# Audio tower on eight cores: gelu kept in PSUM in the tail, halo copies on ScalarE, and fill matmuls counted anew

## The edit

- In the tail (`n > STEPS`), gelu writes back into its E bank in place of the SBUF tile, and the high and low halves read it there. A later user of the bank waits for the low half and not for gelu alone.
- In the tail the halo copies of layers 3 and 4 run on ScalarE, ahead of the weight splits of their step, and no longer on VectorE.
- In step `STEPS + 1` the two transposing turns of group 3 stand ahead of the bias product and of the key and value product.
- The fill counts change; new are 5 fills ("layer 3 norm") and 3 fills after each unit of scores but the last (33 in all).

```diff
-FILL = {"layer 3 gelu": 8, "layer 4 norm": 6, "layer 4 gelu": 6, "layer 5 norm": 6, "layer 5 gelu": 6,
-        "layer 6 norm": 10, "layer 6 gelu": 2, "last norm": 12, "experts norm": 8, "experts input": 4}
+FILL = {"layer 3 norm": 5, "layer 3 gelu": 4, "layer 4 norm": 12, "layer 4 gelu": 9, "layer 5 norm": 11, "layer 5 gelu": 6,
+        "layer 6 norm": 13, "layer 6 gelu": 3, "last norm": 12, "scores": 3, "experts norm": 11, "experts input": 4}
...
+        def gelu_place(u, n):
+
+            return (E[BANK[u]] if n > STEPS else A[STAGE[u]])[:]
...
-                dst, src = act_cols(layer, 0, col, cols, s), A[STAGE[u]][:, c:c + cols]
+                dst, src = act_cols(layer, 0, col, cols, s), gelu_place(u, n)[:, c:c + cols]
...
-            (nc.vector if n > STEPS else nc.gpsimd).tensor_tensor(
-                H[layer][:, :, 0:1], H[layer][:, :, last:last + 1], zeros[:], ALU.add).then_inc(halo[layer], 1)
+            if n > STEPS:
+                ins = nc.scalar.activation(H[layer][:, :, 0:1], H[layer][:, :, last:last + 1], ACT.Copy)
+            else:
+                ins = nc.gpsimd.tensor_tensor(H[layer][:, :, 0:1], H[layer][:, :, last:last + 1], zeros[:], ALU.add)
+            ins.then_inc(halo[layer], 1)
...
-                ins = ops.tensor_tensor(act_cols(layer, 1, col, cols, s), A[STAGE[u]][:, c:c + cols],
+                ins = ops.tensor_tensor(act_cols(layer, 1, col, cols, s), gelu_place(u, n)[:, c:c + cols],
...
-                if prev:
-                    pe.wait_ge(gelu_done, in_order(prev[0], prev[1]))
+                if prev and in_order(*prev) > POOL_UNITS:
+                    wait_low(pe, *prev)
+                elif prev:
+                    pe.wait_ge(gelu_done, in_order(*prev))
...
             conv(G3, n, 0, 4)
+            turn(G3, 1, n)
             with_qkv(join_bias_q, PB1, PB2, slice(0, D))
-            turn(G3, 1, n)
             with_qkv(join_bias_kv, PB1, PB2, slice(D, 3 * D))
+            keep_busy(FILL["layer 3 norm"], E[0][:])
+            turn(G3, 0, n)
             with_qkv(join_kv, PT1, PT2, slice(D, 3 * D))
-            turn(G3, 0, n)
             keep_busy(FILL["layer 3 gelu"])
...
-                if UNITS[u] == (G3, 0):
-                    keep_halo(dve, 3, n, G3, half_count(G3, n, 1))
-                if UNITS[u] == (G3, 1):
-                    keep_halo(dve, 4, n, G3, half_count(G3, n, 1))
...
-                if prev:
+                if prev and n <= STEPS:
                     wait_low(act, prev[0], prev[1])
                 for layer, _, c, cols in unit_target(u, s):
-                    ins = nc.scalar.activation(A[STAGE[u]][:, c:c + cols], E[BANK[u]][:, c:c + cols], ACT.Gelu,
+                    ins = nc.scalar.activation(gelu_place(u, n)[:, c:c + cols], E[BANK[u]][:, c:c + cols], ACT.Gelu,
...
                         if n == STEPS + 1:
                             keep_projection()
+                            keep_halo(act, 3, n, G3, half_count(G3, n, 1))
+                        keep_halo(act, 4, n, G3, half_count(G3, n, 1))
                         split(n)
...
                 if n == MIX_AT:
                     mix(0)
+                else:
+                    keep_warm(FILL["scores"], 0 if n < QT_AT else 6)
```

More of the change, by code:

```diff
@@ L625, in with_qkv, with keep_busy @@
                 nc.tensor.matmul(dst, w2[:], wt["qkv2"][:, cols], start=False, stop=True).then_inc(qkv_made, 1)
-            def keep_busy(count):
+            def keep_busy(count, dst=Y[0][:, 0:4, :].rearrange("p t c -> p (t c)")):
                 for _ in range(count):
-                    nc.tensor.matmul(Y[0][:, 0:4, :].rearrange("p t c -> p (t c)"), WH[:, 0, :], WH[:, 0:COLS // CH, :].rearrange("p t c -> p (t c)"), start=True, stop=True)
+                    nc.tensor.matmul(dst, WH[:, 0, :], WH[:, 0:COLS // CH, :].rearrange("p t c -> p (t c)"), start=True, stop=True)
             n = STEPS + 1
@@ L1198, in _, with keep_warm @@
         def _(pe):
-            def keep_warm(count):
+            def keep_warm(count, bank=7):
                 for _ in range(count):
-                    nc.tensor.matmul(B[7][:], WH[:, 0, :], WH[:, 0:COLS // CH, :].rearrange("p t c -> p (t c)"), start=True, stop=True)
+                    nc.tensor.matmul(B[bank][:], WH[:, 0, :], WH[:, 0:COLS // CH, :].rearrange("p t c -> p (t c)"), start=True, stop=True)
             def turn(src, bank, width, sem_):
```

## What the kernel has to compute

```python
for w, g, b, s in zip(conv_ws, ln_gs, ln_bs, strides):   # 128 channels, strides 5 2 2 2 2 2 2
    h = gelu(layernorm(conv1d(h, w, s), g, b))
h = layernorm(h, fln_g, fln_b) @ proj_w + proj_b         # 192 columns
n = layernorm(h)
q, k, v = split_heads(n @ w_qkv.T)                       # 12 heads of 16
vn = v / norm(v)
out0 = softmax(q[:1] @ k.T * scale) @ v
out_vv = softmax(vn[1:] @ vn.T * scale) @ v
h = h + concat(out0, out_vv) @ w_proj.T + b_proj
n = layernorm(h)
h = h + sum_e(cw[e] * ((silu(n @ w1[e].T) * (n @ w3[e].T)) @ w2[e].T)) \
      + (silu(n @ sw1.T) * (n @ sw3.T)) @ sw2.T
```

## Baseline

| | us |
|---|---|
| median of 3 runs | 287.89 (287.8 to 287.93) |
| the profiled execution's own time | 288.76 |
| its span on the slowest core (core 5) | 286.8 |
| spans of all cores | 282.9 to 286.8 |
| granted clock, mean of each core | 0.953 to 0.970 |
| TensorE, VectorE, ScalarE, GpSimd busy | 243.5, 215.0, 152.7, 148.0 |

### Its profile

One profiled execution on the slowest core, in us unless ns is written; L12 is line 12 of the kernel. 1 busy time (PEld: TensorE's weight loads), 2 busy tenths in 40 slices (PEclk: granted clock), 3 DMA queues, 4 the chain that ended last, 5 costly groups with the idle time before them and its releaser, 6 DMA issues. The chain is left out here.

```text
span 286.8 us, 6963 instructions; the slowest of 8 cores (282.9 to 286.8 us)
## 1 busy us (share of the span) xinstructions
PE 243.5 (85%) x2596; PEld 182.4 (64%) x2596; DVE 215.0 (75%) x726; ACT 152.7 (53%) x277; POOL 148.0 (52%) x166
## 2 busy tenths in 40 slices
PE   1549977999999999889998997885789977989993
PEld 0213964889789889789888986542334746544552
DVE  2483574598898889889998998788577778268966
ACT  2037436939939858786885763851025766142120
POOL 2574436728857786794876754656413153002420
PEclk9999987899999999999999999999999995589997
DMA  4400022010007304501000100000000000000001
GB/s 107 125 11 29 2 57 76 3 44 27 0 27 186 99 19 82 184 2 48 23 2 22 49 2 0 3 0 0 0 2 0 0 5 3 0 0 2 0 0 42
DMA packets 6082, 9.23 MB, mean 32 GB/s; under 512 B 1732, under 2 KB 4320, under 8 KB 6048
## 3 DMA queue, kind: packets, MB, share of 16 engines
q1 hardware_dynamic: 6048, 8.78, 10.9%
HBM read 6.89 MB, written 0.29 MB: 25 GB/s over the span
## 5 line engine op out<-in xcount | busy, mean ns | idle before, releaser
L390 POOL TENSOR_TENSOR act<-gelu,act 128x512 f16<-128x512 f32 (+2 forms) x94 | 99.0, 1059 | 53.7 <-ACT act L353 42.6
L516 PE MATMUL Y<-conv_w_high,act 128*128 128x128 f16 x1104 | 106.8, 222 | 4.4 <-DVE act L390 2.2
L934 ACT ACTIVATE gelu<-E,ident_and_gains,gain_scaled 128x512 f32<-128x512 f32 (+2 forms) x102 | 75.2, 743 | 64.3 <-PE E L556 33.5
L516 PE MATMUL Y<-conv_w_low,act 128*128 128x128 f16 x552 | 98.7, 222 | 0.0
L516 PEld LDWEIGHTS Y<-conv_w_high,act 128*128 128x128 f16 x1104 | 89.6, 100 | 7.4 <-issue 4.6
L516 PEld LDWEIGHTS Y<-conv_w_low,act 128*128 128x128 f16 x552 | 55.2, 100 | 5.3 <-issue 1.5
L353 ACT ACTIVATE act<-gelu 128x512 f16<-128x512 f32 (+2 forms) x84 | 50.4, 608 | 0.7 <-POOL act L382 0.4
L743 DVE BATCH_NORM_STATS2 stats<-Y 128x6 f32<-128x256 f32 x96 | 36.4, 420 | 9.9 <-PE Y L516 9.5
L536 PE MATMUL E<-ident_and_gains,scaled 128*128 128x128 f32 x186 | 29.8, 283 | 4.5 <-DVE scaled L759 4.1
L759 DVE TENSOR_TENSOR scaled<-Y,rsqrt_g 128x512 f32<-128x512 f32 (+3 forms) x49 | 30.7, 658 | 0.8
L536 PEld LDWEIGHTS E<-ident_and_gains,scaled 128*128 128x128 f32 x186 | 21.2, 145 | 10.0 <-DVE scaled L759 6.9
(11 more groups left out here) (331 smaller groups left out, 420.4 us busy)
## 6 DMA issues: line engine op xcount, KB each, us to landing
windows_stacked<-windows_high_low SPq DMA_DIRECT2D x39, 40.0 KB
windows<-in_x SPq DMA_DIRECT2D x32, 40.0 KB
raw<-in_w SPq DMA_DIRECT2D x2, 576.0 KB, 7.8
raw<-in_w SPq DMA_DIRECT2D x4, 288.0 KB, 7.1
raw<-in_w SPq DMA_DIRECT2D x1, 864.0 KB, 8.8
conv_w<-in_wconv SPq DMA_DIRECT2D x1, 832.0 KB, 5.6
front_constants<-in_front SPq DMA_DIRECT2D x1, 364.5 KB, 3.0
w_qkv<-in_wqkv SPq DMA_DIRECT2D x1, 288.0 KB
```

What stands on the lines that cost most here:

```text
L390: ins = ops.tensor_tensor(act_cols(layer, 1, col, cols, s), A[STAGE[u]][:, c:c + cols], act_cols(layer, 0, col, cols, s), ALU.subtract)
L516: last = nc.tensor.matmul(Y[YPAIR[g]][:, n, :], src[:, part, c:c + 255:2], wt_part[:, w + tap, :], start=(k == 0), stop=(k == 3 * taps - 1))
L934: ins = nc.scalar.activation(A[STAGE[u]][:, c:c + cols], E[BANK[u]][:, c:c + cols], ACT.Gelu, scale=gain_s[:, layer:layer + 1], bias=gains ...
```

## Forecast, written ahead of the run

It took TensorE to become the limit before the mixing product; attention's net gain of 0.6 us, up to 1.6, and the tail's 1.1 us together gave 2.1 us off 287.9: 285.7 us, range 284.0 to 288.2.

## Measured

New time over old: 1.0112, so slower.

| | before | changed |
|---|---|---|
| median time, us | 287.91 | 291.43 |
| ratio | | 1.0112 (1.0093 to 1.0131), slower |
| span of the slowest core, us | 286.8 | 289.4 |
| spans of all cores, us | 282.9 to 286.8 | 285.6 to 289.4 |
| granted clock, mean of each core | 0.953 to 0.970 | 0.970 to 0.991 |

A forecast was written before the change was run, and what follows sets the result against it.

The forecast's parts named there:

- The price of the fills: Between the score products: 33 new fills, 7.0 us in all against about 3.7 us idle, start the mixing product about 2.5 us later.
- The clock stays up and the output product shrinks by 2.6 us: Attention, output product: at TensorE's upper clock level its six pairs need about 2.9 us, which saves 2.6 us.
- The fills after the output product give 0.5 us: Ahead of the normed rows' transposes: fills that end about 0.5 us after the rows are ready no longer do so.
- The mixing matmuls may run up to 1 us faster with the clock: Attention, mixing product: up to 1 us more gain if the small mixing matmuls also run faster.
- The tail gives 1.1 us: Tail: sum of 0.9 us at the next convolution and 0.3 us from the second halo copy, less PSUM reading cost.
- the first convolution starts: Tail: the next convolution starts at about 191.0 us instead of 191.96 us, when the fills release TensorE; gain 0.9 us.
- comes with the second: Tail: moving the second halo copy off VectorE gives 0.3 us.
- Reading gelu from PSUM: Tail: reading gelu from PSUM may cost 0.1 us a step.
- gelu starts 0.78 us earlier in the first step: Tail: with halo on ScalarE and layer 3's transposes ahead of the key and value product, gelu starts about 0.6 us earlier.
- The stall of the halo copies: Tail: VectorE's halo copy holds it for 2.13 us; with it on ScalarE, nothing stalls before gelu's cast.
- The way to the other side: Mixing product: clock falls despite the fills, 2.5 us delay paid, nothing returns; 289.3 us with the tail's gain; slower 0.15.

## Review

### Why the prediction was wrong

The prediction gave 285.7 us (284.0 to 288.2; its own terms add up to 285.8) for 291.4 us, and faster for slower. The main cause is the 33 fill matmuls between the score products. They lengthen the scores from 10.31 to 15.33 us; with them alone taken out the kernel took 287.1 us, with one in place of each three 288.2 us, and with the whole attention part as before 286.5 us, 0.6% faster than before.

- *The price of the fills, forecast as 2.5 us: this term was mis-sized, it is 5.0 us.* The forecast set 7.0 us of fills against 3.7 us of idle time, which leaves 3.3 us, and gave 2.5 us without a reason for the rest. Three fills between two score products cost 0.75 us and not three times 0.21, so eleven groups take 8.25 us. The idle time inside the stretch is 3.25 us, since 0.45 us of what was counted lies ahead of the first score product. 10.30 - 3.25 + 8.25 = 15.30 us, against 15.33 us measured. The rows of the kernel before that hold the idle time, TensorE on core 5 (0.66 us more stands ahead of the query weights' first transpose):

```profile
233.54 0.34 PE L1315 MATMUL bank<-values_turned 64*128 64x128 f16 x3 [0.37 <-ACT weights_turned L1491]
234.69 0.34 PE L1315 MATMUL bank<-values_turned 64*128 64x128 f16 x3 [0.82 <-ACT weights_turned L1491]
```

- *The clock stays up and the output product shrinks by 2.6 us: this step failed.* In the changed kernel the clock fell on seven of eight cores, and the output product took as long as before. What it would have given was sized rightly: with the clock kept (the attention fills alone on the kernel before), the stretch from the last mixing matmul to the output product's end took 4.09 us in place of 6.73. But the mixing product, 108 matmuls of 17 columns (a thin stretch), follows the fills, and the clock falls as it ends: 0.07 to 0.78 us behind it on the seven cores. With one 512-column fill after every second head of it, all eight cores kept the clock, and 3.8 us of fills used up the gain (292.4 us). Going by the mean clock of each core, under 0.983 or not (0.970 to 0.976 where the trace shows the fall, 0.991 where it shows none), 19 of 24 cores lost it in three executions of the changed kernel and 6 of 72 in nine of the kernel with the attention fills alone. The latter has the longer tail and so comes to the mixing product 1.2 us later; putting the attention of the changed kernel 1.0 us later, by fills ahead of it, let six of eight cores keep the clock, and still its executions took 290.2 to 295.6 us, since the slowest of eight cores sets the time. So fills ahead of a thin stretch buy a chance and no certainty.
- *The fills after the output product give 0.5 us: they cost 0.9 us.* Eleven in place of eight, at the lower level, take 4.48 us and outlast VectorE's norm. At the upper level eleven take 2.55 us and the transposes wait for VectorE, as forecast. The count was right for a clock that did not come; taking it back to eight with the score fills gone gave 0.5 us.
- *The mixing matmuls may run up to 1 us faster with the clock: they do not.* The 108 of them took 3.31 us before, at the lower level, and 3.01 us in the changed kernel, where the clock falls only behind them. Of the 0.30 us, 0.16 us comes from one longer step ahead of the last 36 (0.31 us from start to start before, 0.15 us now); the other starts are 26.7 ns apart before and 25.4 ns apart now (core 5). The Trainium skill ("TensorE: Matmul & The Clock Gate", section "Wait — 56ns, not 53.3ns?") says that matmuls never start less than about 25 ns apart however few columns they have; the trace agrees, with 25.4 ns at the upper level.
- *The tail gives 1.1 us: right in the sum, 1.23 us, with two misses that cancel.* Of it 1.10 us is there when the first convolution starts (forecast 0.9) and 0.12 us comes with the second (forecast 0.3). Reading gelu from PSUM costs more than the 0.1 us a step that was forecast: VectorE's cast takes 0.70 us for 512 columns in place of 0.43, and 0.62 us in place of 0.43 for the two of 256 columns in the second step, where that eats most of the gain. In its place gelu starts 0.78 us earlier in the first step (0.6 was forecast), and the cast follows it at once instead of 0.58 us after its end. The stall of the halo copies was rightly read as a cost, and its cause is in the trace of the kernel before: two of the three end as a GpSimd weight split ends. GpSimd, then VectorE, core 5:

```profile
186.82 2.37 POOL L1040 TENSOR_TENSOR w_w3a_low<-raw,w_w3a_high 128x1152 f16<-128x1152 f32 x1
...
194.71 3.45 POOL L1040 TENSOR_TENSOR w_w2a_low<-raw,w_w2a_high 128x1728 f16<-128x1728 f32 x1
```

```profile
190.36 0.16 DVE L382 TENSOR_TENSOR act<-act,zeros 128x2 f16<-128x2 f16 x1
190.65 0.43 DVE L351 CAST act<-gelu 128x512 f16<-128x512 f32 x1
...
196.34 1.84 DVE L382 TENSOR_TENSOR act<-act,zeros 128x2 f16<-128x2 f16 x1
```

The splits end at 189.19 and 198.16 us, the copies at 189.21 (187.08 + 2.13) and 198.18 us; the copy at 190.36 us, with GpSimd idle, took 0.16 us. The Trainium skill ("SBUF — State Buffer", section "SBUF: two separate sides") says that a VectorE instruction with two SBUF inputs waits for the end of a GpSimd instruction that reads SBUF and started before it; the trace agrees, as the two ends above lie 0.02 us apart. In the changed kernel ScalarE does the copies, and VectorE's cast follows its gelu. ScalarE, then VectorE, core 5:

```profile
179.13 0.31 ACT L387 ACTIVATE act<-act 128x2 f16<-128x2 f16 x2
```

```profile
187.71 0.70 DVE L355 CAST act<-E 128x512 f16<-128x512 f32 x1 [0.94 <-ACT E L940]
```

- *The way to the other side* was named as it came (the clock falls during mixing, the delay is paid, nothing comes back), with 289.3 us. It came out 2.1 us higher: the delay was 2.5 us longer and the 0.9 us of the eleven fills at the lower level were left out, while shorter stretches elsewhere took part of that back (0.68 us of it in the pipeline, which the change leaves alone). It had too small a chance: it was priced as the exception, though the profile showed a stretch of 17-column matmuls right behind the fills.

Open: why the moment at which the mixing product comes bears on the clock. Later is not simply better. Counted from the first projection transpose to the first mixing matmul, in the traces without fills inside the mixing product: at 63.9 us seven of seven cores lost the clock (the changed kernel), at 64.9 us one of seven (its attention 1.0 us later), at 65.2 us none of eight (the attention fills alone), at 65.5 us one core kept it (core 3 of the changed kernel), and at 66.5 us one core lost it (core 0 of the later attention, with a fall of the clock in its tail).

### What to carry to other kernels

Count a fill by the time from its start to the next useful product, and set it against the idle time inside the stretch that it fills; once no idle time is left, each fill moves all that follows. Fills only pay for a clock if they reach through to the work that the clock speeds up: look for stretches of matmuls with few columns in between, and take the count of later fills from the clock that they will run at. Where the slowest of eight cores is the metric, a measure that keeps the clock on most cores pays in full only where it does so on all: with the attention fills alone, one core that lost it made the difference between 288.9 to 289.9 us and 290.2 to 293.2 us.

### What the runs showed of the hardware

- A stretch in which TensorE is busy by the profile (5.77 of 6 us) still let its clock fall: 108 matmuls of 17 columns, 25 ns apart at the upper level. With one 512-column matmul after every six of them it stayed up on all eight cores.
- The clock's fall depends on more than the instruction stream: the same attention code kept it on eight of eight cores or on one of eight, in kernels that differ by 1.2 us in the tail ahead of it.
- A group of three 512-column fills between 128-column products took 0.75 us at the upper level from its start to the next product, and a single one 0.32 us, where eight in a row start 0.22 us apart ((1.89 - 0.38) / 7, the last one taking 0.38 us).
- A VectorE copy of two elements a partition, started 0.26 us into a GpSimd instruction of 2.37 us, took 2.13 us, and 0.16 us with GpSimd idle.
- VectorE's cast of 128x512 from f32 to f16 took 0.43 us from SBUF and 0.70 us from PSUM.
